# A chain of graph layers on one core: 416 edge tiles for 448, packed block words, byte one-hots for the attention sums, and two alternating accumulators

**Profiler page.** The page is one execution under the profiler, slowest core; times in us unless marked ns, Lnnn a source line. Parts: engine busy times, 40 slices in busy tenths (PEclk is TensorE's granted clock), DMA queues, the critical chain, the costliest instruction groups (busy, mean ns, idle before and its releaser), DMA issues. The chain is left out here.

```text
span 8499.4 us, 98152 instructions
## 1 busy us (share of the span) xinstructions
PE 5626.6 (66%) x19404; PEld 3865.8 (45%) x19405; DVE 4322.5 (51%) x11885; ACT 1309.3 (15%) x3203; POOL 4115.7 (48%) x3925
## 2 busy tenths in 40 slices
PE   6555547884879965576551856894799664777554
PEld 4444433442557743454430623553555443445333
DVE  8777755565832133322337225875578654433334
ACT  0111100001012210010000202442144320111000
POOL 1777762773810037714770015773677555010773
PEclk9999998775989987788775975556955587567776
DMA  1111114995710023332341047885689866201333
GB/s 58 52 52 50 52 54 161 315 315 141 217 54 0 0 68 105 105 43 76 105 101 28 14 143 214 254 251 144 199 247 255 195 188 210 83 23 37 105 105 73
DMA packets 659282, 1040.10 MB, mean 122 GB/s; under 512 B 209079, under 2 KB 477624, under 8 KB 657048
## 3 DMA queue, kind: packets, MB, share of 16 engines
q0 software_dynamic: 187984, 488.66, 22.4%
q1 hardware_dynamic: 471242, 550.83, 20.6%
HBM read 796.33 MB, written 242.86 MB: 122 GB/s over the span
## 5 line engine op out<-in xcount | busy, mean ns | idle before, releaser
L2410 POOL DMA_INDIRECT timed_vk<-vk_table,timed_idx x896 | 880.1, 982 | 339.7 <-issue 222.4
L1560 PE MATMUL mean_out<-mean_row,mean_hot 128*128 128x256 f32 x1792 | 657.7, 531 | 552.8 <-DMA mean_row<-node_table,mean_idx 213.8
L476 POOL DMA_INDIRECT slots<-sort_ring,sort_rows x784 | 810.7, 1034 | 424.5 <-issue 220.1
L1041 POOL TENSOR_TENSOR values_msg<-values_v,scores 128x896 f32<-128x896 f32 (+1 forms) x336 | 615.4, 1834 | 487.7 <-DMA values_v<-v_stream 314.7
L1509 POOL DMA_INDIRECT mean_row<-node_table,mean_idx x448 | 424.6, 948 | 867.8 <-ACT mean_idx L1487 732.6
L1560 PEld LDWEIGHTS mean_out<-mean_row,mean_hot 128*128 128x128 f32 x1792 | 453.3, 265 | 756.5 <-issue 508.0
L1094 PE MATMUL values_out<-values_msg,values_hot 128*128 128x260 f32 (+1 forms) x2688 | 687.1, 400 | 151.5 <-DVE values_hot L1052 113.3
L463 PE MATMUL sort_look<-sort_count,sort_turn_hi 25*128 25x128 f32 x1568 | 367.4, 425 | 503.5 <-ACT sort_turn_hi L427 266.7
L1509 POOL DMA_INDIRECT weighted_row<-node_table,weighted_idx x448 | 424.5, 948 | 491.0 <-ACT weighted_idx L1487 355.2
L1094 PEld LDWEIGHTS values_out<-values_msg,values_hot 128*128 128x128 f32 x2688 | 489.6, 192 | 348.7 <-DVE values_hot L1052 187.0
L1509 POOL DMA_INDIRECT mean_row<-sage_table,mean_idx x448 | 424.6, 948 | 389.6 <-ACT mean_idx L1487 254.1
(11 more groups left out here) (453 smaller groups left out, 10069.2 us busy)
## 6 DMA issues: line engine op xcount, KB each, us to landing
values_v<-v_stream SPq DMA_DIRECT2D x336, 512.0 KB, 4.3
v_stream<-timed_vk SPq DMA_DIRECT2D x224, 384.0 KB, 4.5
v_stream<-score_kv SPq DMA_DIRECT2D x112, 512.0 KB, 5.2
v_stream<-timed_emb SPq DMA_DIRECT2D x224, 128.0 KB, 3.3
sort_row<-in_dst_r_dram SPq DMA_DIRECT2D x49, 512.0 KB
sort_row<-in_src_r_dram SPq DMA_DIRECT2D x49, 512.0 KB
timed_vk<-vk_table,timed_idx POOLq DMA_INDIRECT x896, 4.1
slots<-sort_ring,sort_rows POOLq DMA_INDIRECT x784, 2.1
```

The costliest lines, as they stand in the source:

```text
L476: pool.indirect_dma_start(out=slots[k], out_offset=bass.IndirectOffsetOnAxis(ap=rows[k][:, j:j + 1].bitcast(U32), axis=0), in_=ring[k][:, ...
L1041: nc.gpsimd.tensor_tensor(msg[:, u, :, 0:VW].rearrange("p j (h d) -> p j h d", h=H), v[:, u, :, 0:VW].rearrange("p j (h d) -> p j h d", h= ...
L1560: last = nc.tensor.matmul(out[u % 2][:, j // RUN, 0:D], hot[:, u, j, :], row[:, u, j, :], start=(j % RUN == 0), stop=(j % RUN == RUN - 1))
L2410: pool.indirect_dma_start(out=vk[:, u, j, 0:2 * PROJ], out_offset=None, in_=vk_table, in_offset=bass.IndirectOffsetOnAxis(ap=idx[:, u, j:j ...
```

**Old kernel.**

| | before |
|---|---|
| median of 3 runs | 8506.52 us (8492.42 to 8513.04) |
| span of the profiled execution | 8499.4 us |
| TensorE matmul busy | 5626.6 us (66%) |
| VectorE busy | 4322.5 us (51%) |
| GpSimd busy | 4115.7 us (48%) |
| ScalarE busy | 1309.3 us (15%) |
| moved by DMA | 1040.10 MB |

**Task.**

```python
# layer 0: attention with 8 heads
att = (q[dst] * k[src]).sum(-1) * COEF               # then a softmax over the edges of each dst
message = segment_sum(v[src] * probs[:, :, None], dst, N)
# layer 1: twice
agg = segment_sum(h[src], dst, n) * inv_deg[:, None]
# layer 2: attention with 4 heads and time embeddings, in both directions
att, v = edge_msgs(K[row], Q[col], V[row], e1, e2)
att_i, v_i = edge_msgs(K[col], Q[row], V[col], e2, e1)
att, att_i = seg_softmax(att, col, n), seg_softmax(att_i, row, n)
agg = segment_sum(concat(v * att, e0), col) + segment_sum(concat(v_i * att_i, e0), row)
# layer 3
out = segment_sum(support[edge_col] * edge_val[:, None], edge_row, N_NODES)
```

**Change tried.** Blocks are padded to a multiple of one tile instead of two, so 416 tiles suffice, and every tile has a block number of its own. The four block numbers of a unit are packed into one 20-bit word; an engine loads the word and takes the numbers from it by shift and mask. Every tile's product goes to a PSUM bank of its own and is added by itself, four adds a unit where there were two. The one-hots that the value sums need are made earlier, as bytes: those of direction 0 in `attention_scores`, which keeps them in SBUF and also stores them in DRAM; those of direction 1 in the first `aggregate`, which stores them. Each `timed_scores` loads its set whole (128 x 53,248 bytes) into SBUF. In `attention_values` ScalarE casts them to fp32; VectorE only adds, even tiles into `agg` and odd ones into `odd`, which are joined at the end. In layer 2 that stage has rings of two instead of four for one-hots and messages. In `aggregate` the one-hots are made two units ahead, between the adds.

```diff
-RUN = 2
-ST = 448
-assert NCH * CH * P + NT * (RUN * P - 1) <= ST * P
+ST = 416
+assert (NCH * CH * P + NT * (P - 1)) // P <= ST
...
-def attention_scores(nc, c, slots, lo_rows, q_rows, kv_table, v_stream, scores, blocks):
+def attention_scores(nc, c, slots, lo_rows, q_rows, kv_table, v_stream, scores, blocks, hot8, hot_table):
...
                 sp.wait_ge(gathered[u], (n + 1) * (16 * U))
                 sp.dma_start(v_stream[:, ds((n * R + u) * U, U), :], kv[:, u, :, D:]).then_inc(streamed[u], 16)
+                sp.wait_ge(marked[u], n + 1)
+                sp.dma_start(hot_table[:, ds((n * R + u) * U, U), :], hot8[:, ds((n * R + u) * U, U), :]
+                             ).then_inc(kept8[u], 16)
...
+                mark_nodes(nc, c, hot8[:, ds((n * R + u) * U, U), :], slot[:, ds((n * R + u) * U, U), LO]
+                           ).then_inc(marked[u], 1)
...
-                    last = nc.tensor.matmul(q[u % 2][:, j, :], hotT[:, u, j, :], rowof(q_rows, nb[j // RUN]),
+                    last = nc.tensor.matmul(q[u % 2][:, j, :], hotT[:, u, j, :], rowof(q_rows, nb[j]),
...
-def load_blocks(eng, blocks, unit):
-    return [eng.value_load(blocks[0:1, ds(unit * U + j, 1)], min_val=0, max_val=NT - 1)
-            for j in range(0, U, RUN)]
+def mark_nodes(nc, c, out, lo):
+    return nc.vector.tensor_tensor(out, c["iota"][:, 0:P].unsqueeze(1).to_broadcast([P, U, P]),
+                                   lo.unsqueeze(2).to_broadcast([P, U, P]), ALU.is_equal)
+def load_blocks(eng, words, unit):
+    word = eng.value_load(words[0:1, ds(unit, 1)], min_val=0, max_val=32 ** U - 1)
+    return [((word >> (5 * j)) & 31).with_bounds(min_val=0, max_val=NT - 1) for j in range(U)]
...
-def attention_values(nc, c, name, slots, v_stream, ex, blocks, agg, H, VW):
+def attention_values(nc, c, name, v_stream, ex, words, hot8, agg, odd, H, VW, ring):
...
     W = D + H
     R = 4
     with Phase(nc, name) as ph:
-        slot = ph.sb("slot", [P, ST, PW])
-        hot = ph.sb("hot", [P, R, U, P])
+        hot = ph.sb("hot", [P, ring, U, P])
         v = ph.sb("v", [P, R, U, D])
-        msg = ph.sb("msg", [P, R, U, W])
-        out = [ph.ps(f"out{u}", [P, U // RUN, 512]) for u in range(R)]
-        loaded = ph.sem("loaded")
+        msg = ph.sb("msg", [P, ring, U, W])
...
+        def wait_slot(eng, it, u):
+            if u >= ring:
+                eng.wait_ge(summed[u - ring], it + 1)
+            else:
+                eng.wait_ge(summed[u + R - ring], it)
...
-            sp.dma_start(slot[:], slots.rearrange("(p t) w -> p t w", t=ST)).then_inc(loaded, 16)
...
-                    act.wait_ge(summed[u], it)
+                    m = u % ring
+                    wait_slot(act, it, u)
+                    nc.scalar.copy(hot[:, m, :, :].rearrange("p j n -> p (j n)"),
+                                   hot8[:, ds((it * R + u) * U, U), :].rearrange("p j n -> p (j n)")
+                                   ).then_inc(made[u], 1)
                     last = nc.scalar.copy(
-                        msg[:, u, :, VW:VW + H],
+                        msg[:, m, :, VW:VW + H],
                         ex[:, ds((it * R + u) * (U * H), U * H)].rearrange("p (j h) -> p j h", h=H))
                     if VW < D:
                         act.wait_ge(v_in[u], it * 16 + 16)
-                        last = nc.scalar.copy(msg[:, u, :, VW + H:W], v[:, u, :, VW:D])
+                        last = nc.scalar.copy(msg[:, m, :, VW + H:W], v[:, u, :, VW:D])
...
-                    pool.wait_ge(summed[u], it)
+                    m = u % ring
+                    wait_slot(pool, it, u)
...
             nc.vector.memset(agg[:], 0.0).then_inc(cleared, 1)
+            nc.vector.memset(odd[:], 0.0).then_inc(cleared, 1)
+            dve.wait_ge(cleared, 2)
+            dve.sem_inc(added, 2 * U)
+            with nc.vector.Fori(0, NU // R) as it:
                 for u in range(R):
+                    nb = load_blocks(nc.vector, words, it * R + u)
+                    dve.wait_ge(summed[u], it + 1)
+                    for j in range(U):
+                        dve.wait_ge(added, it * (R * U) + u * U + j + 2 * U - 1)
+                        half = (agg, odd)[j % 2]
+                        row = half[:, ds(nb[j], 1), 0:W].rearrange("p a b -> p (a b)")
+                        nc.vector.tensor_tensor(row, row, out[u % 2][:, j, 0:W], ALU.add).then_inc(added, 1)
+            dve.wait_ge(added, NU * U + 2 * U)
+            nc.vector.tensor_tensor(agg[:], agg[:], odd[:], ALU.add).then_inc(joined, 1)
...
+                    pe.wait_ge(added, it * (R * U) + u * U + U)
                     for j in range(U):
-                        last = nc.tensor.matmul(out[u][:, j // RUN, 0:W], hot[:, u, j, :], msg[:, u, j, :],
-                                                start=(j % RUN == 0), stop=(j % RUN == RUN - 1))
+                        last = nc.tensor.matmul(out[u % 2][:, j, 0:W], hot[:, u % ring, j, :],
+                                                msg[:, u % ring, j, :], start=True, stop=True)
                     last.then_inc(summed[u], 1)
...
-def aggregate(nc, c, name, slots, table, blocks, agg, weighted):
+def aggregate(nc, c, name, slots, table, blocks, agg, weighted, other=None, hot_table=None):
...
+        if other is not None:
+            other_slot, hot8 = ph.sb("other", [P, ST, PW]), ph.sb("hot8", [P, R, U, P], U8)
+            marked, kept8 = ph.sems("marked", R), ph.sems("kept8", R)
...
+            if other is not None:
+                sp.dma_start(other_slot[:], other.rearrange("(p t) w -> p t w", t=ST)).then_inc(loaded, 16)
+                with nc.sync.Fori(0, NU // R) as it:
+                    for u in range(R):
+                        sp.wait_ge(marked[u], it + 1)
+                        sp.dma_start(hot_table[:, ds((it * R + u) * U, U), :], hot8[:, u, :, :]
+                                     ).then_inc(kept8[u], 16)
+                for u in range(R):
+                    sp.wait_ge(kept8[u], 16 * (NU // R))
...
+            def make(n, u, j):
+                if j == 0:
+                    dve.wait_ge(summed[u], n)
+                t = (n * R + u) * U + j
+                made_one = nc.vector.tensor_scalar(
+                    hot[:, u, j, :], c["iota"][:, 0:P], slot[:, ds(t, 1), LO],
+                    slot[:, ds(t, 1), WGT] if weighted else None, ALU.is_equal,
+                    ALU.mult if weighted else ALU.bypass)
+                if j == U - 1:
+                    made_one.then_inc(made[u], 1)
+            def mark(n, u):
+                dve.wait_ge(kept8[u], n * 16)
+                mark_nodes(nc, c, hot8[:, u, :, :], other_slot[:, ds((n * R + u) * U, U), LO]).then_inc(marked[u], 1)
+            def add(n, u, following):
+                nb = load_blocks(nc.vector, blocks, n * R + u)
+                if other is not None:
+                    mark(n, u)
                 for j in range(U):
...
+                    if following:
+                        make(*following, j)
+                    if j == 0:
+                        dve.wait_ge(summed[u], n + 1)
+                    dve.wait_ge(added, (n * R + u) * U + j)
+                    row = agg[:, ds(nb[j], 1), 0:D].rearrange("p a b -> p (a b)")
+                    nc.vector.tensor_tensor(row, row, out[u % 2][:, j, 0:D], ALU.add).then_inc(added, 1)
...
-                    pe.wait_ge(added, (it * R + max(u - 1, 0)) * (U // RUN))
+                    pe.wait_ge(added, (it * R + max(u - 1, 0)) * U)
                     for j in range(U):
-                        last = nc.tensor.matmul(out[u % 2][:, j // RUN, 0:D], hot[:, u, j, :], row[:, u, j, :],
-                                                start=(j % RUN == 0), stop=(j % RUN == RUN - 1))
+                        last = nc.tensor.matmul(out[u % 2][:, j, 0:D], hot[:, u, j, :], row[:, u, j, :],
+                                                start=True, stop=True)
...
+            sp.dma_start(hot8[:], hot_table).then_inc(hot_in, 16)
...
+            hot8, scores = sb("hot8_0", [P, ST, P], U8, part), sb("scores0", [P, ST * 8], stack=part)
...
+            agg, odd = sb("agg0", [P, NT, D + 8], stack=part), sb("odd0", [P, NT, D + 8], stack=part)
+            attention_values(nc, c, "values0", v_stream, scores, c["words"][0], hot8, agg, odd, 8, D, 4)
...
-            aggregate(nc, c, "mean1", slots[0], node_table, c["block_i"][0], agg, False)
+            aggregate(nc, c, "mean1", slots[0], node_table, c["words"][0], agg, False, slots[1], hot_tables[1])
...
+                    with ExitStack() as sums:
+                        agg, odd = (sb(f"{n}{k}_2", [P, NT, D + H2], stack=sums) for n in ("agg", "odd"))
+                        attention_values(nc, c, f"values2{k}", v_stream, scores, c["words"][k], hot8, agg, odd,
+                                         H2, PROJ + TD, 2)
+                        fold_direction(nc, f"fold{k}", agg, both, k == 0)
```

(84 more changed lines are left out.)

31 lines of the change are left out of this document (10 added, 21 removed).

**Outcome.** Change in run time: -4.2%.

The changed kernel takes 8140.33 us (median of 4 runs, 8134.78 to 8158.21) against 8509.78 us for the kernel before in the same runs: a ratio of 0.9582, 95% interval 0.9563 to 0.96. By the medians that is 369 us less. The forecast was 8180 us, range 8080 to 8290.

A forecast was written before the change was run, and what follows sets the result against it. GpSimd's gathers were taken to bound six stages, a circle of TensorE and VectorE the three value sums. Savings of 240 - 65 + 138 + 14, about 325 us, gave 8180 us, range 8080 to 8290 us.

The forecast's parts named there:

- Six gather stages are paced by GpSimd, one gather each 1.25 us, so 32 tiles less save 40 us in each.: Scores, two timed scores, three row aggregations: GpSimd gathers without a pause; each ends about 40 us earlier, 240 us in all.
- The byte one-hots give back 20 us in the scores and 45 us in the timed scores.: Storing 6.8 MB in the scores costs about 20 us; reading it costs 22 us in each timed stage; 65 us together.
- Afterwards TensorE and GpSimd set the value sums, at 2.2 us a unit; three stages save 138 us.: Three value sums: 104 units of some 2.2 us replace 112 of 2.5 us, 229 instead of 282 us each.
- the 7 forecast: Value sums: clearing and joining the second accumulator costs about 7 us.
- VectorE's one-hots are in the circle of the value sums, and alternating accumulators let the adds overlap.: Value sums: VectorE's 1.38 us one-hot and two 0.42 us adds helped pace units; afterwards four overlapping adds take about 1.6 us.
- The softmaxes: Three softmax stages shrink by a fourteenth, some 14 us by estimate.
- The fear that packed words and twice the adds would slow the gather stages beyond the gather's pace: Slower case: six gather stages at 5.4 us a unit, three value sums at 2.9, about 8630 us; slower had chance 0.04.

**Why the forecast held: a total near by luck, with terms off in opposite directions.**

The measured gain, 369 us against 325 forecast, comes from the 32 tiles that are no longer walked. With 448 tiles and all else as changed the kernel took 8589 us, 1.1% more than before; with 416 it took 8140 us. All other parts together give nothing at equal tiles: with the empty slots of both kernels spread over different rows, so that the price of the padding is out, 448 tiles in the changed kernel still cost some 26 us more than in the kernel before. In the value sums the new split of work is what makes single, unpaired tiles affordable, as the runs below show; what packed words and the new order in the aggregations are worth by themselves was not tested.

That the total came out near was luck. The six stages that gather gave 284 us where 175 were forecast, the three value sums 55 where 138 were forecast, and the two misses nearly cancel.

**"Six gather stages are paced by GpSimd, one gather each 1.25 us, so 32 tiles less save 40 us in each."** Right as a pace, too small as a saving. The gathers kept it: 314 in 400 us in the first aggregation after, 1.27 us each. But the step priced the removed tiles at the mean of the others. The kernel before ends on some 30 empty tiles whose slots all read row 0, the changed kernel on some 12. In the kernel before, the last 40 us of timed gathers had 20 of them at 0.40 us of DMA engine time a packet, and in the scores and the timed scores GpSimd stood still for 12 to 15 us among them; in the changed kernel its gathers run to the end at their pace. With the empty slots spread over different rows the kernel before had 32 gathers in those 40 us, at 0.174 us a packet, and took 8398 us instead of 8499 measured beside it. So 101 us were to be had without removing any tile, and at most so much of the 369 us is the price of one row read again and again. In the changed kernel with 448 tiles, some 44 of them empty, the same spreading saved 1.9% of the kernel before, some 164 us (8589 to 8445 us on two chips). Why a packet from such a row takes longer was not tested.

**"The byte one-hots give back 20 us in the scores and 45 us in the timed scores."** Mis-sized: 65 us given back were forecast and some 23 us were measured. The scores ran at 320 GB/s for 308 at an unchanged busy share of DMA (0.97 for 0.96), and in the steady part of the timed scores the gathers kept 1.25 to 1.3 us. The loads of 6656 KB landed after 23.5 us, nearly all under work that was there anyway: taking bytes, marks, stores and loads out shortened the two timed stages by 1.3 and 1.7 us. The price lay elsewhere, in the marks (VectorE's making of the bytes, 0.68 to 0.70 us a unit): without marks and stores the scores were 11.3 us and the first aggregation 9.1 us shorter, and the gather records fell from 976 to 947 ns in the scores. The trace of the changed kernel tells the marks from the stores. Of the 416 gathers of its scores, which take 0.95 us when nothing holds them up, 68 began while a mark ran. 48 of these are longer, and each of the 48 ends 0.82 us after its mark ended; together they lose 12.7 us. In the first aggregation it is 30 gathers and 9.4 us. From there:

```profile
3477.85 0.95 POOL L1532 DMA_INDIRECT mean_row<-node_table,mean_idx  x1 [0.30 <-issue]
3479.04 0.69 DVE L860 TENSOR_TENSOR mean_hot<-iota,mean_other 128x512 uint8<-128x512 f32 x1 [0.90 <-issue]
3479.10 1.46 POOL L1532 DMA_INDIRECT mean_row<-node_table,mean_idx  x1 [0.30 <-issue]
```

These sums leave next to nothing for the stores. The page "SBUF — State Buffer" of the Trainium skill, section "Who interferes with whom", infers that a VectorE tensor_tensor leaves GpSimd's descriptor writing alone. The trace does not speak against that: the 79 gathers of the scores during which a mark began took 0.95 us like all others, so a mark holds up only a gather that begins under it. What such a gather waits for the trace does not show.

**"Afterwards TensorE and GpSimd set the value sums, at 2.2 us a unit; three stages save 138 us."** This step failed; they saved 55. VectorE still set the pace of a unit, that is of four tiles. In the changed kernel, from the timeline of the value sums:

```profile
2291.72 2.05 PE L1105 MATMUL values_out<-values_msg,values_hot 128*128 128x264 f32 x8 [0.21 <-DVE odd L1091]
2292.27 0.43 DVE L1091 TENSOR_TENSOR agg<-agg,values_out 128x264 f32 x1 [0.60 <-DVE odd L1091]
2292.64 0.43 DVE L1091 TENSOR_TENSOR odd<-odd,values_out 128x264 f32 x1
2293.01 0.43 DVE L1091 TENSOR_TENSOR agg<-agg,values_out 128x264 f32 x1
2293.38 0.43 DVE L1091 TENSOR_TENSOR odd<-odd,values_out 128x264 f32 x1
2294.41 0.43 DVE L1091 TENSOR_TENSOR agg<-agg,values_out 128x264 f32 x1 [0.60 <-DVE odd L1091]
```

Four adds take 1.54 us, then 0.60 us pass (1.0 us at the edge of the loop) while VectorE loads a word and takes four numbers from it. The prediction had named the unpacking and left it out of the comparison. With block numbers fixed at build time a unit fell from 2.30 to 1.87 us in layer 0 and the kernel to 8069 us, and VectorE then waited for TensorE. Two smaller terms missed too. The unit before was 2.42 us over the whole stage in layer 0, not 2.5: the stretch that was read, 2100 to 2380 us, runs 8.6 us past the last product. (112 units of 2.5 us are 280 us besides, not 282.) In layer 2, which the step took to be like layer 0, the unit was 2.36 to 2.38 us, with one-hots of 0.70 to 0.73 us in place of 1.38. That leaves about 0.1 us of gain a unit in place of 0.3. And two clears of 5.56 us and a join of 7.03 us lie open at the ends,

```profile
2041.70 5.56 DVE L1077 MEMSET agg<- 128x6600 f32 x1 [1.73 <-issue]
...
2048.58 5.56 DVE L1078 MEMSET odd<- 128x6600 f32 x1 [1.32 <-issue]
2054.25 5.22 PEld L1105 LDWEIGHTS values_out<-values_msg,values_hot 128*128 128x128 f32 x16 [15.03 <-DVEq L1081]
...
2295.99 7.03 DVE L1093 TENSOR_TENSOR agg<-agg,odd 128x6600 f32<-128x6600 f32 x1
```

since TensorE waits for the second clear. That is some 10 us a stage for the 7 forecast. In all, the 55 us saved are what eight units fewer a stage are worth at 2.3 us; the new split of work gave nothing of its own.

**"VectorE's one-hots are in the circle of the value sums, and alternating accumulators let the adds overlap."** (The circle is the loop of waits that sets the time of a unit.) Right, and both parts of the change pay once every tile has an add of its own. The changed kernel with one-hots made in the value sums again took 8245 us, with one accumulator 8457 us, for 8140. On the one-hots, the kernel before shows 1.38 us on average in layer 0 and 0.68 us at the least for the same operation, while adds from PSUM stay at 0.42 us. Of the 112 one-hots of that stage, 108 began while GpSimd's multiply of 1.97 us ran, and each of them ended after it, 107 of them 0.55 us after it; the other four took 0.69 us. Two of them in the trace (start, length; the first multiply ends at 2200.84 and its one-hot at 2201.39):

```profile
2198.93 1.91 POOL L1041 TENSOR_TENSOR values_msg<-values_v,scores 128x1024 f32<-128x1024 f32 x1 [0.41 <-PE values_out L1094]
2199.97 1.42 DVE L1052 TENSOR_TENSOR values_hot<-iota,values_slot 128x512 f32<-128x512 f32 x1
...
2201.53 1.91 POOL L1041 TENSOR_TENSOR values_msg<-values_v,scores 128x1024 f32<-128x1024 f32 x1 [0.68 <-PE values_out L1094]
2202.66 1.32 DVE L1052 TENSOR_TENSOR values_hot<-iota,values_slot 128x512 f32<-128x512 f32 x1
```

So a one-hot that begins under the multiply waits for its end and then still takes 0.55 of its 0.68 us. The same section of the Trainium skill says that a VectorE instruction with two SBUF inputs and a GpSimd instruction that reads SBUF contend for a port that is locked for one of them at a time; the trace agrees.

**The softmaxes** gave 17 us for 14 estimated. The fear that packed words and twice the adds would slow the gather stages beyond the gather's pace did not come true: VectorE was busy 254 of 400 us in the first aggregation and 352 of 440 us in the timed scores, and the gathers kept 1.25 to 1.3 us.

**What to carry to other kernels.**

Before pricing work that is removed at the average of its group, look at where it stands and what it touches: padding that reads one row over and over cost more than twice as much DMA time a packet as real work, and it can be spread over rows in one line without removing any of it. When an engine is to do nothing but short operations, its registers count: list loads, shifts and masks beside the operations. Here they lay open for 0.60 us a unit between adds of 0.43 us, and for next to nothing where one-hots of 1.24 us stood between. A part that looks like the gain, such as a second accumulator, may only pay for the part that is.

**What was not expected of the hardware.**

- A gather queue's packet took 0.40 us of a DMA engine where all slots named one row, 0.174 us where they named different ones, and the gather landed after 8.6 and 3.6 us.
- Eight matmul records whose modelled ends span 2.05 us can follow each other every 1.87 us.
- Dependent adds of 264 columns started 0.72 us apart, independent ones 0.37 us.
- A one-hot of 0.68 us on VectorE that began under GpSimd's multiply ended 0.55 us after the multiply ended, and so took 1.4 us on average.
- A gather of 0.95 us on GpSimd that began while VectorE made byte one-hots ended 0.82 us after they were done, so it took up to 1.48 us; where the byte one-hots began after the gather, it still took 0.95 us.
